# A sequence-model kernel on one core: attention and adapter stages recut into a projection loop and a merged loop, scores in three split passes

**Profile.** The page is one execution under the profiler, slowest core; times in us unless marked ns, Lnnn a source line. Parts: engine busy times, 40 slices in busy tenths (PEclk is TensorE's granted clock), DMA queues, the critical chain, the costliest instruction groups (busy, mean ns, idle before and its releaser), DMA issues. The chain is left out here.

```text
span 1451.2 us, 20581 instructions
## 1 busy us (share of the span) xinstructions
PE 1245.5 (86%) x6331; PEld 876.9 (60%) x6331; DVE 856.0 (59%) x1771; ACT 569.8 (39%) x1720; POOL 542.8 (37%) x557
## 2 busy tenths in 40 slices
PE   1278739999999999999986999999848996499998
PEld 1136636666666666666653878878623453388887
DVE  7979966656655565556654343343386856744442
ACT  3366543566666566655666211111113223000000
POOL 5506635333333333333335221221177743222221
PEclk8668769999999999999997999999959998699999
DMA  4037843200000000000034110010040000011111
GB/s 98 30 106 233 264 146 94 81 1 0 0 0 0 0 0 0 0 0 0 0 76 86 30 43 29 29 43 29 14 160 0 1 1 0 15 44 43 43 43 58
DMA packets 81015, 66.80 MB, mean 46 GB/s; under 512 B 25418, under 2 KB 69580, under 8 KB 80852
## 3 DMA queue, kind: packets, MB, share of 16 engines
q1 hardware_dynamic: 80980, 66.38, 15.1%
HBM read 45.39 MB, written 20.97 MB: 46 GB/s over the span
## 5 line engine op out<-in xcount | busy, mean ns | idle before, releaser
L616 POOL TENSOR_TENSOR pr<-pr,rsum 128x512 f32<-128x512 f32 x128 | 140.5, 1098 | 286.5 <-DVE rsum L705 286.5
L783 PE MATMUL ps<-whi,xhi 128*128 128x512 f32 x384 | 204.7, 533 | 2.0 <-DVE xlo L686 2.0
L888 ACT ACTIVATE pr<-ps,mx 128x128 f32<-128x128 f32 x512 | 180.7, 366 | 62.3 <-DVE mx L701 62.2
L697 DVE TENSOR_TENSOR ps<-ps,mask 128x512 f32<-128x512 f32 x128 | 89.4, 699 | 122.0 <-PE ps L794 121.7
L785 PE MATMUL ps<-whi,xlo 128*128 128x512 f32 x384 | 151.5, 395 | 0.0
L784 PE MATMUL ps<-wlo,xhi 128*128 128x512 f32 x384 | 151.5, 394 | 0.0
L794 PE MATMUL ps<-kT,qT 128*128 128x512 f32 x256 | 135.0, 619 | 3.9 <-ACT pr L888 2.4
L895 ACT ACTIVATE pT<-ps 128x512 f32<-128x512 f32 x128 | 76.7, 599 | 111.6 <-PE ps L800 111.6
L1121 PE MATMUL ps<-wohi,ohi 128*128 128x512 f32 x256 | 110.9, 433 | 8.8 <-DVE wolo L995 8.8
L1003 POOL TENSOR_TENSOR olo<-H,ohi 128x512 fp32r<-128x512 f32 x32 | 41.0, 1284 | 178.3 <-ACT ohi L1178 178.3
L888 ACT ACTIVATION_READ_ACCUMULATOR pr<-ps,mx 128x1 f32 x512 | 104.6, 204 | 0.0
(11 more groups left out here) (296 smaller groups left out, 2568.0 us busy)
## 6 DMA issues: line engine op xcount, KB each, us to landing
s4d_out<-X SPq DMA_DIRECT2D x16, 512.0 KB, 3.2
H<-s4d_out SPq DMA_DIRECT2D x16, 512.0 KB, 4.0
h<-s4d_out SPq DMA_DIRECT2D x16, 512.0 KB, 3.9
out<-work SPq DMA_DIRECT2D x16, 512.0 KB, 2.6
basis<-in_basis SPq DMA_DIRECT2D x8, 512.0 KB, 3.3
wb<-in_L_ffn_W_base SPq DMA_DIRECT2D x16, 256.0 KB
weff_out<-wst SPq DMA_DIRECT2D x16, 256.0 KB, 2.6
H<-in_L_attn_Wq SPq DMA_DIRECT2D x8, 512.0 KB, 4.2
```

The lines of the kernel that those rows point to most:

```text
L616: G.tensor_tensor(tile, tile, rsum[:, g % 2, :].unsqueeze(2).to_broadcast([P, 4, T]), ALU.mult).then_inc(s_pn, 1)
L783: M(out, xhi[:, k, :], whi[:, k, n], start=(k == 0), stop=False)
L888: last = A(pr[:, g % 2, j, :], ps[:, B_S + g % 2, j * T:(j + 1) * T], ACT.Exp, bias=mx[:, g % 2, j:j + 1], scale=SCALE, accum_out=rsum[:, ...
```

**Timings so far.**

- time, median of 3 runs (lowest, highest): 1465.87 us (1454.05, 1466.48)
- the profiled execution: 1452.94 us, span 1451.2 us
- TensorE matmul busy: 1245.5 us (86%)
- VectorE busy: 856.0 us (59%)
- ScalarE busy: 569.8 us (39%)
- GpSimd busy: 542.8 us (37%)
- DMA moved: 66.80 MB

**Computes.**

```
h = s4d(log_dt, x, B, inv_A_real, A_imag)            # (16, 128, 1024)
z = layernorm(h)
q, k, v = rope(z @ Wq), rope(z @ Wk), z @ Wv         # 32 query heads, 8 key/value heads of 32
h = h + softmax(causal(q @ k.T / sqrt(32))) @ v @ Wo # each channel by itself
z = layernorm(h)
h = h + top1_route(z @ route_w) * (z @ A) @ Bw       # 8 experts of rank 16
h = h + autocorrelation_attention(layernorm(h))      # top 6 lags by circular correlation
h = h + layernorm(h) @ (W_base + update) + b_base
```

**Patch.** The attention and adapter stages become two others. `project_phase` loops over 16 groups of eight positions with all 16 channels (128 rows), projects and rotates q, k and v and stores them in memory; its load, its statistics and its transposes are one group ahead, and it also loads and splits Wo. `core_phase` reads q, k and v back channel by channel; its body i makes the attention of channel i, the output projection of channel i - 1 and the adapters of channel i - 2. The scores have operands split into high and low parts (the scale is folded into k, with its sign turned) and three passes. s4d's result is stored by position. In the shift stage the weights of the lags are computed only where the flag is set; before it, `scale` and `shift` are set directly. The diff, cut:

```diff
-                        dst = s4d_out[:, :, bass.ds((i * 2 + par) * HC, HC), :].rearrange("c a t b -> (c a) (t b)")
-                        sp.dma_start(dst, ST[:, par, :]).then_inc(d_st[par], 16)
+                        dst = s4d_out[bass.ds((i * 2 + par) * HC, HC), :, :].rearrange("t c (a b) -> (c a) t b", b=LB)
+                        sp.dma_start(dst, ST[:, par, :].rearrange("p (t b) -> p t b", b=LB)).then_inc(d_st[par], 16)
...
+def project_phase(nc, d, cst, s4d_out, qkv_out, x, xn, xhi, xlo, wraw, d_w, wlo, wohi, woraw, wolo, load_wo, d_wo):
...
+                def load(i):
+                    sp.dma_start(x[:, :], s4d_out[bass.ds(i * TL, TL), :, :].rearrange("t c l -> (t c) l")).then_inc(d_x, 16)
+
+                def store(i, m):
+                    sp.wait_ge(s_qk, i * 3 + m + 1)
+                    if m == 0:
+                        sp.wait_ge(s_v, i + 1)
+                    sp.dma_start(qkv_out[bass.ds(i * TL, TL), :, m * 512:(m + 1) * 512].rearrange("t c n -> (t c) n"), qkv[:, m * 512:(m + 1) * 512]).then_inc(d_st[m], 16)
+
...
+                def body(i, more):
+                    if more:
+                        sp.wait_ge(s_xn, i + 1)
+                        load(i + 1)
+                    for m in range(3):
+                        store(i, m)
+
+                load_wo(sp)
+                body(0, True)
+                with sp.Fori(1, NT - 1) as i:
+                    body(i, True)
+                body(NT - 1, False)
...
+                def body(i, ahead, weights):
+                    if ahead:
+                        stats(i + 1)
+                        normalise(i + 1)
+                    rope(i, 0)
+                    if weights:
+                        low_wo(i - WO_AT)
+                    rope(i, 1)
+                    if ahead:
+                        low_x(i + 1, 0)
+                        low_x(i + 1, 1)
+                    rope(i, 2)
...
+                def project(i, m, split):
+                    out, n = ps[:, B_Q + m, :], slice(m * 512, m * 512 + 512)
+                    wait(pe, s_rp, i, 3, m - 2)
+                    for k in range(KC):
+                        if m == 0 and k % 4 == 0:
+                            pe.wait_ge(s_xlo, i * 2 + k // 4 + 1)
+                        if split and k in (0, 5):
+                            pe.wait_ge(s_wlo[k // 5], m + 1)
+                        M(out, xhi[:, k, :], whi[:, k, n], start=(k == 0), stop=False)
+                        M(out, xhi[:, k, :], wlo[:, k, n], start=False, stop=False)
+                        last = M(out, xlo[:, k, :], whi[:, k, n], start=False, stop=(k == KC - 1))
+                        if m == 2 and k == 3:
+                            last.then_inc(s_free, 1)
+                    last.then_inc(s_qkv, 1)
+
+                def body(i, ahead, split):
+                    project(i, 0, split)
+                    project(i, 1, split)
+                    if ahead:
+                        transpose_x(i + 1)
+                    project(i, 2, split)
...
+                def evict_x(i):
+                    for half in range(2):
+                        if half:
+                            wait(act, s_qkv, i, 3, 0)
+                        else:
+                            wait(act, s_free, i, 1, 0)
+                        act.wait_ge(s_tx, i * 2 + half + 1)
+                        A(xhi[:, 4 * half:4 * half + 4, :].rearrange("p k t -> p (k t)"), ps[:, B_R + half, :], ACT.Copy).then_inc(s_txe, 1)
...
-def attention_phase(nc, d, cst, s4d_out, HO, wraw, d_w, whi, load_wo):
-def lora_phase(nc, d, cst, s4d_out, HO, adapt, up, wo, d_wo):
+def core_phase(nc, d, cst, s4d_out, qkv_out, HO, adapt, up, wohi, wolo):
...
+        AT = [0, 3, 5, 7, 8, 10, 13, 14, 16]
...
+                def maxima(i, g):
+                    dve.wait_ge(s_sc, i * NG + g + 1)
+                    tile = ps[:, B_S + g % 2, :].rearrange("p (h k) -> p h k", k=T)
+                    V.tensor_tensor(tile, tile, mask[:, :].unsqueeze(1).to_broadcast([P, 4, T]), ALU.subtract).then_inc(s_msk, 1)
+                    dve.wait_ge(s_msk, i * NG + g + 1)
+                    V.tensor_reduce(mx[:, g % 2, :], tile, AX.X, ALU.min).then_inc(s_mx, 1)
+
+                def sums(i, s):
+                    n = i * NG + s - 1
+                    dve.wait_ge(s_exp, n + 1)
+                    V.reciprocal(rsum[:, (s - 1) % 2, :], rsum[:, (s - 1) % 2, :]).then_inc(s_rc, 1)
+
+                def low_q(i, j, bank):
+                    dve.wait_ge(s_qe, 2 * i + j + 1)
+                    V.tensor_tensor(qlo[:, j, :, :].rearrange("p g t -> p (g t)"), ps[:, B_X + bank, :],
+                                    qhi[:, j, :, :].rearrange("p g t -> p (g t)").bitcast(F32), ALU.subtract).then_inc(s_ql, 1)
+
+                def low_k(i, j, bank):
+                    dve.wait_ge(s_ke, 2 * i + j + 1)
+                    for jj in range(4):
+                        rows = slice(32 * jj, 32 * jj + 32)
+                        last = V.scalar_tensor_tensor(klo[rows, j, jj, :], ps[rows, B_X + bank, P:2 * P], -SCALE, khi[rows, j, jj, :].bitcast(F32),
+                                                      ALU.mult, ALU.subtract)
+                    last.then_inc(s_kl, 1)
...
+                def body(z):
+                    i = z.i
+                    for s in range(NG):
+                        if z.core:
+                            maxima(i, s)
+                        if z.has(s, 1):
+                            sums(i, s)
+                        if s == 0 and z.lora:
+                            residual(i - 2, 1)
+                            stats(i)
+                        if s == 1 and z.core:
+                            low_q(i, 1, 0)
+                            low_k(i, 1, 1)
+                        if s == 1 and z.lora:
+                            normalise(i)
+                        if s == 3 and z.wo:
+                            low_output(i - 1, 1)
+                        if s == 4 and z.lora:
+                            choose(i)
+                        if s == 5 and z.ahead:
+                            low_q(i + 1, 0, 1)
+                        if s == 6 and z.ahead:
+                            low_k(i + 1, 0, 0)
+                        if s == 6 and z.wo:
+                            residual(i - 1, 0)
+                        if s == 7 and z.core:
+                            low_output(i, 0)
+                        if s == 7 and z.lora:
+                            finish(i)
...
+                def scores(i, g):
+                    if g % 4 == 0:
+                        pe.wait_ge(s_ql, 2 * i + g // 4 + 1)
+                        pe.wait_ge(s_kl, 2 * i + g // 4 + 1)
+                    wait(pe, s_exp, i, NG, g - 1)
+                    out = ps[:, B_S + g % 2, :]
+                    qh, ql = qhi[:, g // 4, g % 4, :], qlo[:, g // 4, g % 4, :]
+                    kh, kl = (a[:, g // 4, :, :].rearrange("p j t -> p (j t)") for a in (khi, klo))
+                    M(out, qh, kh, start=True, stop=False)
+                    M(out, qh, kl, start=False, stop=False)
+                    M(out, ql, kh, start=False, stop=True).then_inc(s_sc, 1)
...
+                def body(z):
+                    i = z.i
+                    for s in range(NG):
+                        units = list(range(AT[s], AT[s + 1])) if z.wo else []
+                        if z.core:
+                            scores(i, s)
+                        output(i, units[:1])
+                        if z.has(s, 2):
+                            probsT(i, s)
+                        output(i, units[1:2])
+                        late = (s - 3) % 4 == 0
+                        if z.has(s, 3) and not late:
+                            values(i, s)
+                        output(i, units[2:])
+                        if z.has(s, 3) and late:
+                            values(i, s)
+                        if z.first and s >= 4:
+                            adapters(s)
+                        if s == 0 and z.core:
+                            wait(pe, s_out, i, 2, -4)
+                            transpose_q(i, 1, 0)
+                            transpose_k(i, 1, 1)
+                        if s == 2 and z.lora:
+                            transpose_xn(i, z.core)
+                        if s == 3 and z.lora:
+                            routes(i)
+                        if s == 4 and z.ahead:
+                            transpose_q(i + 1, 0, 1)
+                        if s == 5 and z.ahead:
+                            if z.lora:
+                                pe.wait_ge(s_rae, i - 1)
+                            transpose_k(i + 1, 0, 0)
+                        if s == 5 and z.lora:
+                            transpose_wh(i)
+                        if s == 6 and z.lora:
+                            update(i, z.ahead)
...
+                def body(z):
+                    i = z.i
+                    for s in range(NG):
```

(191 more changed lines are left out.)

683 lines of the change are left out of this document (238 added, 445 removed).

**After the run.** Run time went up by 1.8%.

The changed kernel takes 1488.16 us (median of 4 runs, 1484.26 to 1491.44) against 1462.66 us of the kernel before in the same series (median of 4, 1454.05 to 1466.48): a ratio of 1.0182, 95% interval 1.0123 to 1.024. It is slower by 1.8%, where 1442 us was forecast and 1473 us was the upper end of the range.

What follows compares the result with a forecast made beforehand. TensorE was taken to bound both recut stages: from 232 us, 15 x 19 + 34 + 15 x 31 + 30 = 814 against 820 us. With the shift stage minus 15 us, likeliest minus 22: 1442 us, range 1408 to 1473.

Steps and rivals of the forecast that it cites:

- The period of the merged loop: Merged loop: a 29.5 us step plus 1.5 us of waits, entered as 31 us for each of 15 channels.
- the round sum allowed for them: Merged loop: 1.5 us of waits allowed, with VectorE and ScalarE estimated at 70% of a 29.5 us step.
- The work of that loop: Merged loop: a step of 29.5 us, before the 1.5 us allowed for waits.
- 49.4 us of old work: Old attention loop (about 34.3 us) and the loop behind it (15.1 us): TensorE's work per channel, moved but not removed.
- The rival named in the forecast: In-order chain through scores, maxima, exponentials, transposes does not fit: 5 us waits a channel, about 1490 us; slower by over 1%: 0.18.
- The scores in three split passes: Attention scores: three split passes take 0.69 us against 0.86 us a product, saving 1.4 us a channel, 21 us over 15.
- The projection loop: Load behind a store awaiting the last rotation: transposes late by about 1.5 us in each 17.6 us; entered as 19 us.
- The gap between the loops: Between the two loops: 45 us, with TensorE busy 27, falls to one core-only step plus the boundary's cost.
- The boundary: Behind the projection: costs about 10 us for stores, loads and transposes.
- the first step: Start of the merged loop: one core-only step of about 24 us.
- The shift stage: With most of the VectorE chain gone, the stage ends with GpSimd, about 9 us sooner.
- a sum of 15 us less: Whole kernel: terms with the shift stage give minus 15 us; minus 22 us, with somewhat smaller waits, taken as likeliest.

**Why the prediction was wrong.**

The main cause: in the two new loops TensorE waits 4.4 us for each channel (3.0 us in the merged loop, 1.4 us in the projection loop), where it waited 0.9 us in the old ones, and its work is only 1.2 us shorter. Over 15 channels that is 35 us, of 40 us by which these stages grew in the trace. It is shown by taking waits away with the work unchanged. With the load issued ahead of the stores, and two of the 16 units of the output projection (a unit is the three products of one block, 0.7 us) moved to later steps, the kernel took 1445.51 us, ratio 0.9931 to the kernel before, where the changed kernel has 1.0182. The first edit alone gave 1466.62 us (ratio 1.0066), the second alone 1472.08 us (ratio 1.0106). With both, TensorE's idle time in the recut stages fell from 92.4 to 55.6 us (40.7 us in the kernel before), and these stages took 840.9 us in the trace against 840.8 us before: the recut was then worth nothing by itself, and what was gained has the size of the shift stage's gain.

The steps of the forecast, one by one:

- **The period of the merged loop was forecast as 31 us (29.5 of work, 1.5 of waits); it is 33.46 us (30.46 and 3.00).** This is the step that failed most: 2.46 us x 15 = 37 us. Its waits were twice the round sum allowed for them, 1.5 us a channel or 22 us. They had been sized from the load of VectorE and ScalarE, 70% of the step; that load came out as 67% and 64% of the longer period. What decided was not the load, but how much work TensorE has in its order between the instruction that starts a short chain and the one that needs its end: one unit of 0.7 us more in that place cut each of two waits by 0.7 us.
- **The work of that loop was 0.96 us a channel too low, another 14 us, and the forecast's own terms say so.** 49.4 us of old work less 1.4 us for the scores and 17.6 us for the projection leave 30.4 us, not 29.5, and 30.46 us was measured. That 49.4 us served so well is in part luck: the old loop of output projection and adapters was taken as 15.1 us from a count of products in a window and is 15.55 us, and the 34.3 us of the attention loop held 0.9 us of waits that were counted as work.
- **The rival named in the forecast, 5 us of waits a channel and about 1490 us, gave nearly the right time, by luck.** The merged loop, of which it spoke, waited 3.0 us; the rest of the loss came from the loop's work and from the gap. Its reason was only half right too: not the chain of scores, maxima and exponentials, which had slack for the 1.4 us of work moved, but two side chains that stand behind it in the order of ScalarE and VectorE: the copy of the values with its low part, and the low part of the next keys.
- **The scores in three split passes were to save 1.4 us a channel.** TensorE's work fell by 1.24 us, about what the issue times said, but none of it reached the end: with one fp32 product again the period is 33.45 us against 33.46 and the kernel takes 1486.31 us against 1488.16. VectorE has to make a low part of the keys, and TensorE waits 1.28 us for it. The Trainium skill, "FP8 and Floating Point Precision", section "TensorE Precision Notes", says that a true fp32 product takes four passes; as an estimate from that, three split passes would take three quarters of it. The trace comes near but does not reach it: 0.69 against 0.86 us, four fifths.
- **The projection loop, forecast as 19 us a group with the load late behind the stores, was right in size and reason:** 18.5 to 18.9 us, and 17.22 us with the load ahead of the stores.
- **The gap between the loops was to shrink from 45 to 34 us; it is 46 us.** The boundary took 12.7 us (10 forecast) and the first step 33.6 us (24 forecast). The forecast gave the first step the time of one channel's attention alone and overlooked that it now also prepares the adapters' matrices: without them it took 25.4 us. The 45 us were misread too: the window reached 8 us into the output projection, and between the same ends the old gap was 38.5 us, so the recut made it longer by 7.7 us.
- **The shift stage was to end 9 us sooner, with GpSimd.** Right: 10.0 us between the two traces, and 7.8 us by medians (9.6 us by ratios) with the old stage put back. The Trainium skill, "SBUF — State Buffer", section "Who interferes with whom", says that a tensor_tensor of VectorE with both inputs in this memory contends with GpSimd's reads. The trace before agrees: a subtraction and a minimum of 16 columns took 4.53 and 4.43 us while GpSimd subtracted, and others of the same shape 0.19 us.
- **From a sum of 15 us less the forecast went to 22 us less, for waits "somewhat smaller".** No row gave these 7 us, and the waits were larger.
- **Not forecast:** the correlation stage, whose code is the same, took 179.3 us in place of 170.9. No run shows it to be an effect of the change: in four variants of the changed kernel the same stage took 172.5, 173.8, 175.7 and 179.4 us, shorter at a higher granted clock (below). All of them lie above the one trace of the kernel before, so that the change has no part in it is not shown either.

Together: 37 us (merged loop) and 12 us (gap), less 2 us elsewhere, are the 47 us by which the correlation began later than forecast, 1093 in place of 1046 us.

Left open: whether the split scores pay once the waits are gone; fp32 scores were run only with the waits in place. The remaining waits of the merged loop with the two units moved (0.39, 0.58, 0.39 and 0.26 us a channel) were not taken apart.

**What to carry to other kernels.**

When stages are recut around a bound engine, sum its work first, and then walk through its order for each chain that leaves it and comes back: the wait is the chain's length minus the work placed in between, and a load of about 65% on the other engines did not tell it here. Here the queue issued in program order, so a load that stood behind a store that waits came late, 1.4 us of TensorE in each group; issue such a load when its buffer is free. A faster product is worth only what is left after the operations that prepare its operands; read their price where their result is awaited.

**What the runs showed of the hardware.**

The correlation stage runs the same code in every kernel here, and in the six traces compared its time goes with the granted clock of TensorE over the stage. The changed kernel's window of it:

```profile
1093.40:1272.70 179.30, 148.60 (x448) 74.36 (x448) 116.88 (x304) 42.46 (x80) 101.22 (x180) 0.83 0.09 33
```

The columns are those of the windows above; 0.83 is the mean granted clock. At a mean granted clock of 0.89 it took 170.9 us (the kernel before), at 0.87 172.5 and 173.8 us, at 0.85 175.7 us and at 0.83 179.3 and 179.4 us. As the clock falls TensorE's busy time grows, from 139.97 to 148.60 us for the same 448 records. The mean is one of stretches at two levels: in the changed kernel 1100 to 1124 us and 1200 to 1212 us were granted 0.50 (1.2 GHz), 1134 to 1152 us 1.00 (2.4 GHz). Why it was granted less in some executions was not looked into. So the profiled execution of one kernel can stand 8 us from another's in a stage that no one touched, and stages have to be compared before spans are.
